# A two-layer gated cross-attention and mixture kernel: fewer fills, GpSimd scalings with two operations, context loads that wait for no slot, and a new order of the work

### What is the reference?

```
x = x + tanh(g_xattn[0]) * attention_4_heads(layernorm(x), ctx)       # Wq, Wk, Wv, Wo, bo
x = x + tanh(g_ffn[0])   * (h @ W + b + h @ lilora)                   # lilora = up_aux @ (lora_up @ (lora_down @ down_aux))
x = x + tanh(g_xattn[1]) * attention_1_head(layernorm(x), ctx, ctx)   # scores not scaled
x = x + tanh(g_ffn[1])   * (self_attention_16_heads(h) + moe(h))      # h = layernorm(x)

gate = softmax(h @ W_gate + b_gate);  top_g, top_i = top_k(gate, 2)
combine = sum(one_hot(top_i, 8) * top_g[..., None], axis=2)
moe = einsum('bsef,bse->bsf', einsum('bsd,edf->bsef', h, W_experts) + b_experts, combine)
```

### What was edited?

- Fills: the buffers of the four sequences become one tensor each, and GpSimd fills them with 12 instructions after the first where it took 41.
- Scalings: the `tensor_scalar` calls on GpSimd that had one operation and None get a second one, a multiplication by 1.0 (the wo, wf, wv and wvg gates, the bias gate, t2 and l1q).
- Context slots: sequences 2 and 3 of the transposed context are loaded into the two expert buffers, which are not yet in use, and the loads wait for nothing. The first two expert loads wait for these instead.
- Loads: x of sequences 1 and 0 goes first, the LoRA factors ahead of the third context, and the gates fifth.
- `project_k` begins when the high parts are there, and waits for the low parts between its terms.
- Order: all lists and TURNS are reordered; the LoRA product comes earlier on TensorE, GpSimd's subtractions (`less_*`, `probs0_lo`) stand further apart, and the products on 32 rows (`scores2`, `scores2_T`) alternate with expert products.

```diff
--- before.py
+++ after.py
@@ -42,10 +42,10 @@
 TURNS = (
-    "k1 v0 b1 a1 v1 d1 b2 k3 b3 a3 c3 G0 F0 t0 t1 G1 E1 F1 E2 q2 E3 H3",
-    "k1 v0 b1 a1 v1 d1 b2 k3 b3 a3 c3 s0 t0 t1 q1 p0 G2 G3 q2 H2 F3 p3",
-    "k0 a0 b0 c0 d0 k2 c1 a2 v2 c2 d2 A0 d3 v3 s0 H0 s1 q0 q1 p0 t2 s2 p1 H1 I1 p2 s3 t3 q3 p3 I3",
-    "k0 a0 b0 c0 d0 k2 c1 a2 v2 c2 d2 A0 d3 v3 E0 s1 q0 I0 t2 s2 p1 F2 p2 s3 t3 q3 I2",
+    "k1 v0 a1 v1 c1 a2 k3 c2 d2 c3 v3 E0 G1 s1 I0 E1 F1 G3 H2 q2 E3 I2 H3",
+    "k1 v0 a1 v1 c1 a2 k3 c2 d2 c3 v3 t0 F0 s1 q1 G2 s2 p1 E2 q2 t3 p2 p3",
+    "k0 a0 b0 b1 c0 d0 k2 d1 b2 v2 b3 a3 A0 d3 t0 s0 q0 t1 q1 t2 p0 s2 p1 F2 I1 s3 t3 p2 p3 q3",
...
@@ -144,7 +144,9 @@
         wex_hi, wex_lo = pair("wexs", [P, KD, E, D])
-        ctf, kvs = sb("ctf", [P, 2, KD, LK]), sb("kvs", [P, 2, LK], F16)
+        ctf01, kvs = sb("ctf01", [P, 2, KD, LK]), sb("kvs", [P, NB, LK], F16)
+        ctf = [ctf01[:, b] for b in range(2)] + [wex[:, b].rearrange("p k e n -> p (k e n)")[:, 0:KD * LK].rearrange(
+            "p (k l) -> p k l", k=KD) for b in range(2)]
         kvA = each("kvA", [P, 3, LK], F16)
         keys = each("keys", [P, 2 * NKC * DN], F16)
...
+        early_all = sb("early", [P, NB, 2 * V0], F16)
+        early = [early_all[:, b] for b in BATCHES]
...
-        mx0, m0h = each("mx0_", [LQ, P]), each("m0h", [P, LQ], F16)
+        mx0_all = sb("mx0", [LQ, NB, P])
+        mx0, m0h = [mx0_all[:, b] for b in BATCHES], each("m0h", [P, LQ], F16)
...
-        v2 = pairs("v2_", [LQ, H1, HD1 + 1])
+        v2_all = pair("v2", [LQ, NB, H1, HD1 + 1])
+        v2 = [(v2_all[0][:, b], v2_all[1][:, b]) for b in BATCHES]
...
@@ -258,18 +265,14 @@
         HB, WB = slice(0, KD * LQ), slice(KD * LQ, (KD + 1) * LQ)
         FILLED_KV = 1
-        FILLED_ALL = FILLED_KV + 1 + 4 + 9 * NB
+        FILLED_ALL = FILLED_KV + 1 + 2 + 3 + 4 + 2
...
             def load_ctx_T(b):
-                if b >= 2:
-                    sp.wait_ge(*ctT[0].after("lo", b - 2))
-                    sp.wait_ge(*ctT[1].after("lo", b - 2))
-                sp.dma_start(ctf[:, b % 2], ctx_T[b]).then_inc(ct_in.sem(b), DMA)
+                sp.dma_start(ctf[b], ctx_T[b]).then_inc(ct_in.sem(b), DMA)
...
+            def load_wk():
+                sp.dma_start(lin[:, WK], w_lin[:, WK]).then_inc(wk_in, DMA)
...
             def load_experts(j):
-                if j >= 2:
+                if j < 2:
+                    sp.wait_ge(*ctT[0].after("lo", j + 2))
+                    sp.wait_ge(*ctT[1].after("lo", j + 2))
+                else:
                     sp.wait_ge(*wex_s[j - 2].after("lo"))
                 sp.dma_start(wex[:, j % 2], w_exp[:, :, 2 * j:2 * j + 2]).then_inc(wex_in[j], DMA)
...
+            load_x(1)
+            load_x(0)
+            load_wk()
             load_ctx_T(0)
-            sp.dma_start(lin[:, WK], w_lin[:, WK]).then_inc(wk_in, DMA)
-            load_x(0)
-            sp.dma_start(cst[:], consts).then_inc(ident_in, DMA)
-            sp.dma_start(lin[:, WV], w_lin[:, WV]).then_inc(wv_in, DMA)
+            load_ident()
+            load_gates()
             load_ctx_T(1)
-            sp.dma_start(lin[:, WQ], w_lin[:, WQ]).then_inc(wq_in, DMA)
-            load_x(1)
-            sp.dma_start(c16[:], consts16).then_inc(consts_in, DMA)
-            sp.dma_start(kr[:], k_rows).then_inc(consts_in, DMA)
-            sp.dma_start(gate_in[:], gates).then_inc(gates_in, DMA)
+            load_wq()
+            load_x(2)
+            load_wv()
+            load_lora()
+            load_wo()
             load_ctx_T(2)
-            load_x(2)
-            sp.dma_start(lin[:, WO], w_lin[:, WO]).then_inc(wo_in, DMA)
-            sp.dma_start(stack_f[:], b_lin).then_inc(blin_in, DMA)
+            load_x(3)
+            load_consts()
+            load_blin()
+            load_wf()
             load_ctx_T(3)
-            load_x(3)
-            for t, w in ((ldT, lora_downT), (dax, down_aux), (luT, lora_upT), (uaT, up_auxT)):
-                sp.dma_start(t[:], w).then_inc(lora_in, DMA)
-            sp.dma_start(lin[:, WF], w_lin[:, WF]).then_inc(wf_in, DMA)
-            sp.dma_start(last[:], last_rows[:, 0:NR]).then_inc(wf_in, DMA)
-            for t, w in ((l1q, w_l1qT), (l1k, w_l1kT), (l1r, last_l1q), (wv1, w_l1v)):
-                sp.dma_start(t[:], w).then_inc(layer1_in, DMA)
-            for t, w in ((wqk, w_qk), (wvg, w_vg)):
-                sp.dma_start(t[:], w).then_inc(ffn1_in, DMA)
+            load_ffn1()
+            load_layer1()
+            load_ctx_n(0)
             load_experts(0)
+            load_ctx_n(2)
+            load_ctx_n(1)
             load_experts(1)
-            load_ctx_n(0)
-            load_ctx_n(1)
-            load_ctx_n(2)
-            load_ctx_n(3)
             load_experts(2)
             load_experts(3)
-            for b in BATCHES:
-                store(b)
+            load_ctx_n(3)
+            store(0)
...
@@ -384,12 +428,20 @@
                 return terms if stationary_w else [(m, w) for w, m in terms]
             def project_k(b):
-                pe.wait_ge(*wk_s.after("lo"))
-                pe.wait_ge(*ctT[0].after("lo", b))
-                pe.wait_ge(*ctT[1].after("lo", b))
+                pe.wait_ge(*wk_s.after("hi"))
+                pe.wait_ge(*ctT[0].after("hi", b))
                 take("k", b)
-                for m in range(KD):
-                    end = group(shared("k", b)[:, m, 0:LK], kv_terms(WK, slice(m * P, (m + 1) * P), slice(0, LK), b, True))
+                o = shared("k", b)
+                terms = [kv_terms(WK, slice(m * P, (m + 1) * P), slice(0, LK), b, True) for m in range(KD)]
+                for n in range(5):
+                    if n == 1:
+                        pe.wait_ge(*ctT[0].after("lo", b))
+                    if n == 2:
+                        pe.wait_ge(*wk_s.after("lo"))
+                    if n == 3:
+                        pe.wait_ge(*ctT[1].after("lo", b))
+                    for m in range(KD):
+                        end = mm(o[:, m, 0:LK], *terms[m][n], start=(n == 0), stop=(n == 4))
...
@@ -615,140 +667,140 @@
             project_k(0)
             rows_T(0, 0)
             project_k(1)
+            project_q(0)
+            lora_1()
             rows_T(0, 1)
-            project_q(0)
             scores0(0, 0)
+            lora_2()
+            project_v(0)
+            scores0(1, 0)
             project_q(1)
             rows_T(0, 2)
-            project_v(0)
-            scores0(1, 0)
-            lora_1()
             max0_T(0)
+            scores0(1, 1)
+            lora_3()
+            scores0(0, 1)
             scores0_T(0, 0)
-            scores0(1, 1)
-            lora_2()
+            project_v(1)
+            scores0_T(1, 0)
             project_q(2)
-            scores0_T(1, 0)
-            scores0(0, 1)
+            max0_T(1)
+            rows_T(0, 3)
             project_k(2)
-            project_v(1)
-            max0_T(1)
             scores0_T(0, 1)
-            lora_3()
...
             scores1(3)
+            project_qk(1)
             out1(2)
-            scores2(1, 0)
             max1_T(3)
-            project_qk(1)
+            max2_T(0)
             experts(2, 0)
             scores1_T(3)
-            max2_T(0)
             scores2(0, 1)
+            scores2_T(1, 0)
+            sums1(3)
             scores2(1, 1)
-            sums1(3)
-            scores2_T(1, 0)
-            project_vg(1)
+            rows_T(3, 2)
             out1(3)
-            rows_T(3, 2)
             max2_T(1)
+            project_qk(2)
+            scores2_T(1, 1)
             experts(3, 0)
-            scores2_T(1, 1)
-            project_qk(2)
+            project_vg(2)
+            scores2(1, 2)
+            experts(0, 1)
             scores2_T(0, 0)
-            experts(0, 1)
-            scores2(1, 2)
-            project_vg(2)
             rows_T(3, 3)
+            experts(1, 1)
             scores2(0, 2)
-            experts(1, 1)
+            experts(2, 1)
+            scores2_T(0, 1)
+            project_vg(3)
+            project_qk(3)
+            experts(0, 2)
+            experts(1, 2)
             max2_T(2)
-            scores2_T(0, 1)
-            experts(0, 2)
...
@@ -807,9 +859,7 @@
             def ctxT_hi(b):
                 act.wait_ge(*ct_in.after("c", b))
-                if b >= 2:
-                    act.wait_ge(*ctT[1].after("lo", b - 2))
-                act.activation(kvs[HD0:P, b % 2], ctf[HD0:P, b % 2, 1, :], ACT.Copy, scale=SX).then_inc(ctT[1].sem(b), 1)
+                act.activation(kvs[HD0:P, b], ctf[b][HD0:P, 1, :], ACT.Copy, scale=SX).then_inc(ctT[1].sem(b), 1)
...
@@ -1420,20 +1470,16 @@
             def fill_rest():
                 pool.memset(b_o[:], 0.0).then_inc(filled, 1)
                 for t in (p_hi, p_lo):
-                    for s in range(2):
-                        pool.memset(t[:, s, :, LQ:P], 0.0).then_inc(filled, 1)
-                for b in BATCHES:
```

(236 more changed lines are left out.)

209 lines of the change are left out of this document (105 added, 104 removed), and 1 row of the table TURNS.

### Where does the old version spend its time?

One profiled execution on the slowest core, in us unless ns is written; L12 is line 12 of the kernel. 1 busy time (PEld: TensorE's weight loads), 2 busy tenths in 40 slices (PEclk: granted clock), 3 DMA queues, 4 the chain that ended last, 5 costly groups with the idle time before them and its releaser, 6 DMA issues.

```text
span 141.8 us, 3947 instructions; the slowest of 8 cores (137.0 to 141.8 us)
## 1 busy us (share of the span) xinstructions
PE 124.1 (88%) x1485; PEld 93.8 (66%) x1485; DVE 94.9 (67%) x217; ACT 87.3 (62%) x185; POOL 94.4 (67%) x168
## 2 busy tenths in 40 slices
PE   6946496989899997979989999999999999999970
PEld 2223493648798866867868789678786677776750
DVE  0508967353488797858657697999786896475351
ACT  3309716372755587954635756865889779766930
POOL 8924781249859959888986418916828417977863
PEclk9999959556999999999999999999999999999997
DMA  4999888962021021280000007000000000010102
GB/s 124 207 273 277 212 278 250 321 213 102 5 78 37 0 71 44 60 259 16 0 0 5 0 5 221 0 0 5 5 0 0 5 2 5 0 37 0 32 5 65
DMA packets 6398, 11.41 MB, mean 80 GB/s; under 512 B 992, under 2 KB 2424, under 8 KB 6380
## 3 DMA queue, kind: packets, MB, share of 16 engines
q1 hardware_dynamic: 6380, 11.16, 26.9%
HBM read 10.70 MB, written 0.46 MB: 79 GB/s over the span
## 4 chain that ended last, share of the span: by engine, by line
PE 54%; DVE 12%; POOL 12%; issue 7%; ACT 5%; DMA 5%; SPq 1%; POOLq 1%; DVEq 0%
PE quad L338 23%; PE path_ps L338 17%; DMA ctf<-in_ctx_T 5%; PE quad L584 4%; POOL ln_rs L1447 3%; POOL p_lo L1458 3%; PE quad L460 3%; POOL ln_ve L1444 2%; POOL ln_sh L1450 2%; PE quad L565 2%; DVE mx L1249 2%; DVE mx L1167 1%; ACT xn L825 1%; PE quad L589 1%; DVE ln_st L1139 1%
## 5 line engine op out<-in xcount | busy, mean ns | idle before, releaser
L1529 POOL TENSOR_TENSOR xres<-xres,lin 112x256 f32<-112x256 f32 x32 | 26.1, 820 | 10.1 <-ACT lin L921 8.7
L921 ACT ACTIVATE lin<-quad,cgS 112x256 f32<-112x256 f32 x32 | 13.2, 474 | 5.2 <-PE quad L338 4.5
L1444 POOL TENSOR_SCALAR ln_ve<-ln_mv 112x1 f32<-112x1 f32 x16 | 5.3, 328 | 14.6 <-DVE ln_mv L1142 13.9
L1458 POOL TENSOR_TENSOR p_lo<-pT,p_hi 125x896 f16<-125x896 f32 (+1 forms) x8 | 11.5, 1457 | 4.5 <-ACT p_hi L853 4.5
L825 ACT ACTIVATE xn<-xres,ln_sh,ln_rs 112x255 f32<-112x255 f32 (+1 forms) x16 | 9.5, 596 | 5.9 <-POOL ln_sh L1450 5.9
L338 PE MATMUL quad<-wexs_hi,xT_hi 128*112 128x512 f16 x32 | 12.4, 388 | 0.0
L1447 POOL TENSOR_TENSOR ln_rs<-ln_ve,cst 112x1 f32<-112x1 f32 x16 | 9.9, 617 | 3.6 <-DMA cst<-in_consts 1.1
L338 PE MATMUL quad<-wexs_hi,xT_lo 128*112 128x512 f16 x32 | 12.1, 379 | 0.0
L338 PE MATMUL quad<-wexs_lo,xT_hi 128*112 128x512 f16 x32 | 12.1, 379 | 0.0
L1167 DVE TENSOR_REDUCE mx<-quad 112x2 f32<-112x750 f32 x8 | 7.5, 941 | 6.8 <-PE quad L433 6.8
L413 PE MATMUL path_ps<-cst,xn 112*128 112x112 f32 x32 | 6.3, 281 | 5.6 <-ACT xn L825 5.6
(11 more groups left out here) (208 smaller groups left out, 462.9 us busy)
## 6 DMA issues: line engine op xcount, KB each, us to landing
wex<-in_w_exp SPq DMA_DIRECT2D x4, 512.0 KB, 6.9
ctf<-in_ctx_T SPq DMA_DIRECT2D x4, 375.0 KB, 5.0
keys<-in_ctx_n SPq DMA_DIRECT2D x4, 375.0 KB
lin<-in_w_lin SPq DMA_DIRECT2D x5, 256.0 KB, 6.2
last_ex<-in_last_rows SPq DMA_DIRECT2D x4, 256.0 KB, 7.7
last<-in_last_rows SPq DMA_DIRECT2D x1, 516.0 KB, 5.8
wqk<-in_w_qk SPq DMA_DIRECT2D x1, 512.0 KB, 7.4
xres<-in_x SPq DMA_DIRECT2D x4, 112.0 KB, 5.0
```

What stands on the lines that cost most here:

```text
L921: act.activation(part[:, e, :], shared("EFHI"[j], b)[0:LQ, 0, n * D:(n + 1) * D], ACT.Identity, scale=cgS[b][:, e:e + 1]).then_inc(weighed ...
L1458: pool.tensor_tensor(p0(p_lo, b)[:, :, cs, :, 0:LQ].rearrange("p r c j q -> p r (c j) q"), p0T(b)[:, :, cs].rearrange("p r c (j q) -> p r ...
L1529: pool.tensor_tensor(xres[:, b], xres[:, b], part[:, e, :], ALU.add).then_inc(added.sem(b), 1)
```

### What were the times without the change?

| | |
|---|---|
| time, median of 3 runs (lowest to highest) | 146.47 us (145.92 to 148.39) |
| time of the profiled execution | 143.58 us |
| its span on the slowest core, 4 (all cores) | 141.8 us (137.0 to 141.8) |
| granted clock of TensorE, core 4 (all cores) | 0.947 (0.947 to 0.985) |
| busy: TensorE matmul, VectorE, ScalarE, GpSimd | 124.1, 94.9, 87.3, 94.4 us |
| chain of waits: TensorE, VectorE, GpSimd, issue, ScalarE, DMA | 54%, 12%, 12%, 7%, 5%, 5% of the span |

### What did the forecast say?

The prediction took TensorE to bound the kernel, with time to be won only in the first 70 us: 146.5 - 2.5 (start) - 1.7 (middle) = 142.3 us, range 138.0 to 146.0.

### Faster or slower?

The kernel now needs 4.8% less time.

The changed kernel takes 134.71 us, the median of 10 runs (133.89 to 135.91); the kernel before, run beside it, 146.1 us (140.57 to 148.39). The ratio is 0.9518, 95% interval 0.9425 to 0.9611. The median span of the eight cores of a run is steadier than the time: 131.4 us over the runs of the changed kernel (131.1 to 131.8), 138.1 us over 21 runs of the kernel before (136.5 to 141.5), a ratio of 0.952.

A forecast was written before the change was run, and what follows sets the result against it.

The forecast's parts named there:

- the start: First 36 us: the gap before TensorE shrinks but does not close, and less is lost to the clock; 2.5 us gained.
- the middle: From 36 to 70 us: three gates and l1q save about 3.5 us of GpSimd, half reaching TensorE; 1.7 us gained.
- the mixing of 32-row products with expert ones: From 100 to 135 us, TensorE busy for 34.72 of 35 us: same products issued, so nothing gained.
- four causes: At the start: x first, context loads without slot waits, keys starting on high parts, earlier LoRA; together 2.5 us.
- The clock: From 20 to 36 us TensorE works at a mean granted clock of 0.65, losing some 5 us.
- The fills: GpSimd's merged buffer fills: they end before anything waits for them, so nothing gained.
- The strongest case against the forecast: Early: first context lands later, new orders open waits, TensorE stays at low clock through 36 us; about 147 us.

### Why the prediction had the direction right and the size too small

The prediction was 142.3 us, 138.0 to 146.0, worked out as 2.5 us from the start and 1.7 us from the middle, 2.9% of 146.5. Measured is 4.8% (ratio 0.9518, interval 0.9425 to 0.9611), which makes 139.4 us of those 146.5; the measured median itself, 134.71 us, lies below the range. The main cause of the outcome is that the order of the engines' lists and the sequence of the loads were changed together: with both, the median core's span falls from 138.1 to 131.4 us, and with either alone by 0.5 us at most (new order with the old loads: 138.3 us, and 137.6 with the gates early; old order with the new loads: 138.9, and 141.0 with x late).

**TensorE is the bound, and little is won late.** The prediction expected nothing from the mixing of 32-row products with expert ones in the last third; this held nearly. With the same 1485 matmuls, TensorE's matmuls fill 90% of the span where they filled 88%; the lead on the kernel before is 6.1 us when 70 of 126 us of TensorE work are done, and 6.6 at the end. The 34.72 of 35 us from 100 to 135 us, on which the forecast rested, were the slowest core's; on core 2 it was 32.41. What the mixing gives by itself was not run.

**The start was counted at 2.5 us; it gave 4.8.** This is the step that failed, in its size and in its causes. The prediction took the gap ahead of TensorE for something that sooner data would shrink but not close, and named four causes that would add up: x first, context loads that wait for no slot, keys that start on high parts, LoRA earlier. Two of the four are worth nothing in the changed kernel: with x loaded as late as before it has a span of 130.9 us, and with the two slots and their waits 131.2, against 131.4. And the causes do not add up. Each engine works its list in order, so a list that asks for a late load early stands in front of it with everything behind it. With the new lists and the old loads ScalarE stood 5.43 us in front of 2 KB of gates, and TensorE waited behind it; with the gates early, TensorE still waited 2.4 us for LoRA factors and 3.7 us for a context part held up behind x. With the old lists and the new loads, x late, it waited 4.43 us behind a context that is now loaded later. Where both agree, most of these waits go. The Trainium skill says the same of the engines: on the page "PSUM — Partial Sum Buffer", section "Engine vs sequencer instructions", the queues of ScalarE, VectorE and GpSimd are first in, first out, and matmuls keep program order; the traces agree, with the 5.43 and 2.4 us.

TensorE's waits from 8 to 36 us on core 2, whose span is near the median, before and then after (engine line, releaser: us in total, times, longest us):

```profile
PE path_ps L413 <- ACT xn L825: 2.8, 2, 1.6
PE quad L338 <- DVE linw_lo L1085: 1.6, 1, 1.6
PE quad L460 <- ACT m0h L805: 1.1, 2, 0.6
PE path_ps L441 <- DVE mx L1167: 0.8, 1, 0.8
PE quad L338 <- ACT pT L843: 0.6, 1, 0.6
PE quad L433 <- ACT qx_hi L805: 0.4, 1, 0.4
```

```profile
PE quad L444 <- POOL kvA L1568: 2.3, 1, 2.3
PE path_ps L493 <- DVE mx L1217: 0.4, 1, 0.4
PE path_ps L465 <- ACT xn L875: 0.3, 1, 0.3
PE quad L512 <- DVE mx L1217: 0.2, 1, 0.2
PE quad L512 <- DVE keys L1182: 0.2, 1, 0.2
```

7.3 us of waits become 3.4, and 2.3 of these are the first context, which lands later because x goes ahead of it. Of all the other waits 1.1 us are left. What the keys' start on high parts and the earlier LoRA product give by themselves was not run.

**The clock.** The prediction saw 5 us lost to a granted clock of 0.65 from 20 to 36 us. That was the slowest core's; on core 2 the same stretch was at 0.99 before and still lost its waits. The low clock made some cores of the kernel before slower than the others (137.0 to 141.8 us in one run), and after the change that stretch ran at 1.00 on the slowest core too. The median core's lead is mostly one of idle time: over the eight cores of a profiled run TensorE was idle for 18.0 us before and 12.5 after (medians), and its matmuls took 119.8 and 118.5 us. In the runs that changed only the order or only the loads, the clock was a second loss: the median of the cores' mean granted clock was 0.952 to 0.962 in these four, and 0.978 before and 0.977 after the change. With the new order, the old loads and the gates early, TensorE's idle time in the profiled run was 16.2 us, 1.8 below the kernel before, and its matmuls took 121.2 us, 1.4 more. So the new order by itself does save some waiting, and the lower clock takes most of that back. How much of the 6 us between such a half and the whole change is waiting and how much clock, no run shows apart.

**The middle, from 36 to 70 us, was counted at 1.7 us; the scalings give 1.1 by the span and 1.5 by the time.** The prediction took 3.5 us off GpSimd, of which half was to reach TensorE. The mechanism was right and the total near, its two factors were not, so the near total is in part luck. With the seven scalings back at one operation the kernel takes 136.23 us against 134.71. The gates fell from about 1.6 to 0.70 us each, as estimated. The two halves of l1q, which were to get faster, rose from 0.94 to 1.71 us each. So three gates and l1q saved about 2.6 - 1.5 = 1.1 us of GpSimd and not 3.5, but nearly all of it reached TensorE and not half: on core 2, with the scalings slow, GpSimd ends the scaling of wv at 38.79 us instead of 37.28, and the transposes of the second normalisation of sequence 0 start at 43.73 us instead of 42.04.

**The fills were to give nothing, as they end before anything waits for them.** The outcome agrees, though no run undid them alone; the reason is another. The merged fills end no sooner: at 5.8 us after the change and at 5.8 us before. Before, GpSimd's part of the first context stood right behind them (on core 2 it begins at 5.86 us, while ScalarE had begun its own at 4.53), but TensorE then waited for weights. After, GpSimd waits 2.1 us for that context.

**The strongest case against the forecast** was that the first context lands later, that the new orders open waits, and that TensorE stays at the low clock through 36 us. The first part happened: TensorE starts the first keys at 8.5 us instead of 8.0 and ends them at 11.5 instead of 9.8 (medians of the cores). The clock has a part in this: on core 2 the first four of these matmuls start 0.31 us apart, where it was 0.16 us before. The rest did not happen: the waits went down, and from 20 to 36 us the clock was 1.00 on all cores. With the old loads the new lists did open such waits.

### What carries over to other kernels?

Where every engine works a fixed list, the sequence of loads and the lists are one schedule: read, for each engine, the first instruction that waits for a transfer and what stands behind it, and change both together. Undoing one half of such a change says little of what that half is worth, as it opens new waits; the pair has to be judged as a whole, and then each part that is independent (slots, x first, scalings) by itself. Size a gap on a typical core first, and the loss to the clock on the slowest core by itself; compare the granted clocks of two runs before a difference is put down to waits alone.

### What did the runs show of the hardware that was not expected?

- A second operation on GpSimd's `tensor_scalar` does not always help: a multiplication by 1.0 behind a multiplication took 128 x 512 float32 from 1593 to 699 ns, but behind a subtraction it took 128 x 255 from 941 to 1715 ns on core 1, and 954 again when it was taken away. The two differ in the first operation and in the shape, and no run tells which of them decides.
- A lower clock cost the two kernels differently. In the changed kernel, over 12 runs, the cores with a mean granted clock of 0.995 or more had a median span of 131.0 us and those at 0.965 to 0.975 132.1; in the kernel before, over 21 runs, it was 136.5 us at 0.985 to 0.995 and 139.9 at 0.950 to 0.965. With x late the mean clock was 0.987 to 1.000 on all cores of the profiled run, and the median span was 130.9 us; the change itself, at 0.973 to 0.985 in its profiled run, had 131.4. On core 2, between 10 and 20 us, the change had 0.89 with matmuls for 9.30 us, and with x late it was 1.00 with 7.96 us. A likely reading, not shown by a run of its own as x comes later there too, is that at the lower level TensorE filled time in which it would otherwise have waited.
